# A post-norm decoder layer with a mixture of experts: the router work of batch 1 moved one or two expert tiles later

## The chip, the cores and the metric

The kernel runs on one core of a Trainium2 chip. The metric is the device time of one execution in microseconds (us), the median of three timed runs. Before the change it is 457.21 us (456.69 to 457.44).

## The reference

`x` is 2 x 512 tokens of width 128. Three residual blocks follow each other, each with a layer norm behind it; all arithmetic is float32.

```python
x = _layernorm(x + attn(x))            # 16 heads, differential attention, causal
x = _layernorm(x + xattn(x, ctx_768))  # 16 heads of 64, 154 context rows
x = _layernorm(x + ffn(x))             # mixture of 8 experts, top 2

def ffn(x):                            # xf is x as 1024 x 128
    probs = softmax(xf @ Wr + br)      # 8 experts
    topw, topi = top_k(probs, 2); topw /= topw.sum()
    c = zeros(1024, 8) with topw at topi
    # per expert e, F = 512:
    h = gelu(xf @ Wi_e + bi_e) * sigmoid(xf @ Wg_e + bg_e)
    r = xf + (h @ Wo_e + bo_e)
    y_e = (r - mean(r)) * rsqrt(var(r) + 1e-12) * g_e + b_e
    return sum_e c[:, e] * y_e
```

Only the two chosen experts of a token matter, so the kernel sorts the tokens by expert and computes only those.

## The kernel before, in words

All five engines run their own instruction lists, written out by hand; semaphores tie them together. The two attention blocks end near 310 us. The rest, which the change touches, is the expert stage.

**Tiles.** Each batch of 512 tokens has 1024 (token, expert) pairs; padded per expert they make at most 15 tiles of 128 rows. Batch 0 gives tiles 0 to 14, batch 1 tiles 15 to 29. For a batch the *router* does, in this order: transpose the second-norm output (`turn_x2`, `copy_x2T`), multiply it by the router weights (`logits`), softmax with the exponentials on ScalarE (`take_logits`, `gate_exponentials`), two arg-max rounds (`pick_first`, `pick_second`), a prefix product on TensorE that counts the tokens ahead of each token per expert (`prefix`), from it the row number of each pair (`take_slots`), and the map from tile to expert (`map_tiles`). GpSimd then scatters the rows into sorted order in memory (`scatter`, 8 indirect transfers, L866), and SyncE loads the sorted rows back (`load_rows`, L543 to L545). Batch 0's router runs in the cross-attention. Batch 1's router runs between the tiles of batch 0, and its rows are needed when tile 15 is turned.

**The loop.** In pass n TensorE does, in this order: the up projections of tile n (`up`, L1827 and L1830), the side work of the pass, the transpose of the rows of tile n+2 (`turn_rows_of`, L1811), the transposes of the hidden rows of tile n-1 (`turn_hidden`, L1843), in one early pass `turn_x2(1)` (L1681), and the down projection of tile n-2 (`down`, L1857 and L1861). Side work is `logits(1)` (L1691), `prefix(1)` (L1699 to L1705) and, in passes 9 to 12 and 18 to 21, work for the beta rows. R(n) below stands for the row transpose of pass n.

ScalarE in pass n: gelu and tanh of tile n (L730, L732), the high part of the rows of tile n+2 (`high_rows`, L723), the gate exponentials in one pass, the copy of the hidden transposes of tile n-1 (L739). The exponential and the gelu need different tables, which are loaded in between.

VectorE in pass n: `gated(n)` (L1234), `low_rows(n+2)` (L1226), then `take_logits` or `take_slots` where the pass has it, a step for the beta rows (`copy_gates` L1255, `add_beta` L1263), `take_down(n-2)` (L1245 to L1249, it ends with one tile's result in `z`), and behind it `pick_first`, `pick_second` or `map_tiles`.

SyncE stores each tile's `z` to memory (L552) in order of tiles. Behind the store of tile 4 (`ROWS_AFTER = 4`) it waits until all scatters of batch 1 have landed, then issues `load_rows(1)`, then goes on with the store of tile 5. `z` has four buffers (`Z_RING = 4`): `take_down(n)` waits until the store of tile n-4 has landed.

**Waits that matter.** R(n) waits until `low_rows(n+1)` is done (semaphore `x_low`), since the two share a pair of buffers. `prefix` and `logits` write a part of the bank that the row transposes write too, so the row transpose of the pass after `logits(1)` waits for VectorE's `take_logits(1)`, that of the pass after `prefix(1)` waits for `take_slots(1)`, and that of the pass after a beta step waits for VectorE's beta step (`side_taken(n - 3)` in `turn_rows_of`). `prefix(1)` waits for `pick_second(1)` (semaphore `both_ready`) and for `low_rows` of the row transpose before it.

Of the kernel before, what the change touches and what calls it, by code (L numbers as in the profile page):

```python
# [83 lines left out]
Z_RING = 4  # L84
SPLIT_ORDER = list(range(3, NE)) + [0, 1, 2]

LOGITS_TILE, PICK_TILES, SLOTS_TILE, TILE_MAP_TILE = 2, (3, 4), 5, 6
SCATTER_AFTER, ROWS_AFTER = 4, 4
BETA_TILES = [(9, 10, 11, 12), (18, 19, 20, 21)]
GATHER_AFTER, COMBINE_TILE = GT + 3, GT + 9  # L90
# [63 lines left out]
def decoder_layer(nc, A, out):  # L154
    ctx = ExitStack()
    with ctx:
# [408 lines left out]
        def _(act):  # L565
# [96 lines left out]
            def copy_x2T(b):  # L662

                act.wait_ge(S["x2T_ready"], b + 1)
                nc.scalar.copy(x2T[:, b * TB:(b + 1) * TB], bank[6 + b]).then_inc(S["x2T_copied"], 1)
# [16 lines left out]
            def gate_exponentials(b):  # L682

                own = slice(b * QT, (b + 1) * QT)
                act.wait_ge(S["gate_exp_in"], b + 1)
                nc.scalar.activation(gatew[:, 1, own, :], gatew[:, 0, own, :], ACT.Exp).then_inc(S["gate_exp"], 1)
# [31 lines left out]
            def high_rows(n):  # L718

                act.wait_ge(S["xT_ready"], n + 1)  # L720
                if n >= 2:
                    act.wait_ge(S["up_ready"], 2 * (n - 1))
                nc.scalar.copy(rows_T[:, n % 2, 0, :], bank[ROWS_T_BANK][:, P * (n % 2):P * (n % 2 + 1)]).then_inc(S["x_high"], 1)  # L723

            def activations(n):

                if n >= 2:
                    act.wait_ge(S["hidden_done"], n - 1)
                act.wait_ge(S["up_ready"], 2 * n + 1)
                nc.scalar.activation(gelu[:, n % 2, :], bank[UP_BANK[n % 2][0]], ACT.Gelu).then_inc(S["gelu_done"], 1)  # L730
                act.wait_ge(S["up_ready"], 2 * n + 2)
                nc.scalar.activation(gate[:, n % 2, :], bank[UP_BANK[n % 2][1]], ACT.Tanh, scale=0.5).then_inc(S["tanh_done"], 1)  # L732

            def copy_hidden(n):

                act.wait_ge(S["hT_ready"], n + 1)
                if n >= 2:
                    act.wait_ge(S["down_ready"], n - 1)
                nc.scalar.copy(hidden_T[:, n % 2, :, :],  # L739
                               bank[HIDDEN_BANK].rearrange("p (f s) -> p f s", f=FT)).then_inc(S["hT_copied"], 1)  # L740
# [3 lines left out]
            for n in range(TILES + 1):  # L744
                if n < TILES:
                    activations(n)
                if n + 2 < TILES:
                    high_rows(n + 2)
                if n == PICK_TILES[0]:
                    gate_exponentials(1)  # L750
                if n:
                    copy_hidden(n - 1)
                if n == 1:
                    copy_x2T(1)

            act.wait_ge(S["final_scales"], 1)
# [129 lines left out]
        def _(dve):  # L886
# [30 lines left out]
            def norm_roots(tiles):  # L917

                mv, _, v, y, tmp = norm_space(tiles)
                link(nc.vector.tensor_scalar(v, mv[:, :, 1], LN_EPS, None, ALU.add))  # L920
                rsqrt(y, v, tmp)
# [477 lines left out]
        def _(pe):  # L1399
# [7 lines left out]
            for b in range(NB):  # L1407
                for j in range(QT):
                    n = b * QT + j
# [268 lines left out]
            def turn_x2(b):  # L1678
                pe.wait_ge(S["x2_ready"], b + 1)
                for t in range(QT):  # L1680
                    ins = nc.tensor.transpose(bank[6 + b][:, t * P:(t + 1) * P], x2[:, QT * b + t, :], ident)  # L1681
                ins.then_inc(S["x2T_ready"], 1)
# [26 lines left out]
            for b in range(NB):  # L1709
# [40 lines left out]
                for t in range(QT):  # L1750
                    n = QT * b + t
# [35 lines left out]
            def side_work(n):  # L1787

                if n == LOGITS_TILE:
                    pe.wait_ge(S["x_low"], n + 2)  # L1790
                    logits(1)
                if n == SLOTS_TILE:
                    pe.wait_ge(S["x_low"], n + 2)
                    prefix(1)
                for b in range(NB):
                    if n in BETA_TILES[b]:
                        side_taken(n - 1)
                        pe.wait_ge(S["x_low"], n + 2)
                        step = BETA_TILES[b].index(n)
                        (turn_gates if step < 2 else beta_rows)(b, step % 2)  # L1800

            def turn_rows_of(n):

                b, t = divmod(n, GT)
                rows_ready(pe, n)
                if n:
                    pe.wait_ge(S["x_low"], n)
                else:
                    pe.wait_ge(S["xexp_done"], NB * XT)
                side_taken(n - 3)  # L1810
                nc.tensor.transpose(bank[ROWS_T_BANK][:, P * (n % 2):P * (n % 2 + 1)], slot_rows[b][:, t, :],  # L1811
                                    ident).then_inc(S["xT_ready"], 1)

            def up(n):

                b, t = divmod(n, GT)
                at = places_of[n] * (2 * F)
                pe.wait_ge(S["x_low"], n + 1)
                for m in range(2):
                    to = bank[UP_BANK[n % 2][m]]  # L1820
                    if n >= 2:
                        pe.wait_ge([S["gelu_done"], S["tanh_done"]][m], n - 1)
                    elif n == 1 or m:
                        pe.wait_ge(S["xnorm_done"], XOB * NT)
                    else:
                        pe.wait_ge(S["slots_ready"], 1)
                    nc.tensor.matmul(to, select[0:96, b, t:t + 1].broadcast_to([96, P]), expert_rows[:, m * F:(m + 1) * F],  # L1827
                                     start=True, stop=False)
                    for part, half in ((0, 0), (0, 1), (1, 0)):
                        ins = nc.tensor.matmul(to, rows_T[:, n % 2, half, :],  # L1830
                                               w_flat[:, bass.ds(at + (part * NE * 2 * F + m * F), F)],
                                               start=False, stop=(part == 1))
                    ins.then_inc(S["up_ready"], 1)

            def turn_hidden(n):

                pe.wait_ge(S["hidden_done"], n + 1)
                if n:
                    pe.wait_ge(S["hT_copied"], n)
                else:  # L1840
                    pe.wait_ge(S["xproj_taken"], NB)
                for f in range(FT):
                    ins = nc.tensor.transpose(bank[HIDDEN_BANK][:, f * P:(f + 1) * P], hidden[:, n % 2, f * P:(f + 1) * P], ident)  # L1843
                ins.then_inc(S["hT_ready"], 1)

            def down(n):

                b, t = divmod(n, GT)
                home = bank[DOWN_BANK[n % 2]]
                if n >= 2:  # L1850
                    pe.wait_ge(S["z_ready"], n - 1)
                elif n:
                    pe.wait_ge(S["x2T_copied"], NB)
                else:
                    pe.wait_ge(S["xtr_copied"], 2 * NT)
                    pe.wait_ge(S["wo_loaded"], 16 * 4)
                nc.tensor.matmul(home[:, 0:2 * D], select[0:96, b, t:t + 1].broadcast_to([96, P]), expert_rows[:, 2 * F:ER],  # L1857
                                 start=True, stop=False, skip_group_check=True)
                pe.wait_ge(S["hT_copied"], n + 1)
                for f in range(FT):  # L1860
                    ins = nc.tensor.matmul(home[:, 0:D], hidden_T[:, n % 2, f, :],  # L1861
                                           wo_flat[:, bass.ds(places_of[n] * (FT * D) + f * D, D)],
                                           start=False, stop=(f == FT - 1), skip_group_check=True)
                ins.then_inc(S["down_ready"], 1)
# [15 lines left out]
            def load_places(b):  # L1880

                pe.wait_ge(S["tiles_ready"], b + 1)
                words = [nc.tensor.value_load(tile_map[0:1, b, n:n + 1], min_val=0, max_val=NE ** DIGITS - 1) for n in range(2)]
                return [words[t // DIGITS] // NE ** (t % DIGITS) % NE for t in range(GT)]
# [10 lines left out]
            for n in range(TILES + 2):  # L1895
                if n == GT - 1:
                    places_of = places_of + load_places(1)
                if n < TILES:
                    up(n)
                side_work(n)  # L1900
                if n + 2 < TILES:
                    turn_rows_of(n + 2)
                if 1 <= n <= TILES:
                    turn_hidden(n - 1)
                if n == 1:
                    turn_x2(1)
                if n >= 2:
                    down(n - 2)
# [45 lines left out]
```

## Time and profile before

| | |
|---|---|
| timed runs, median (range) | 457.21 us (456.69 to 457.44) |
| profiled execution, its own time | 454.69 us |
| span in the profile, first to last instruction | 452.6 us |
| busy: TensorE (PE) | 402.4 us, 89% |
| busy: VectorE (DVE) | 307.8 us, 68% |
| busy: ScalarE (ACT) | 219.9 us, 49% |
| busy: GpSimd (POOL) | 106.5 us, 24% |
| mean granted TensorE clock | 0.964 |

The time minus the span is what lies around the program. In the rows further down PE is TensorE, PEld its weight loads, DVE VectorE, ACT ScalarE, POOL GpSimd, and SPq the queue of SyncE's transfers. L1234 is line 1234 of the kernel. The time of an instruction is its start in us from the span's start, then its duration. In brackets stands how long the engine sat idle before it and what released it. Instructions of one engine may overlap a little.

### The profile page before, as it was taken

Reading aid. Unit: us, or ns where it says so; the run is one execution under the profiler, and the core shown is the slowest. Engines: PE = TensorE matmul, PEld = TensorE weight load, DVE = VectorE, ACT = ScalarE, POOL = GpSimd, SP = SyncE. Lnnn points to the kernel's source line nnn. Section 1 sums busy time; section 2 is a strip of 40 time slices with the busy share of each in tenths; the row PEclk is TensorE's granted clock in tenths of the full one; section 3 lists DMA queues with packets and bytes.
Section 4 is the critical chain, followed back from the end, with each engine's and each line's share of the span. In section 5 each row is a group of like instructions: output and inputs, shape, how many; then the busy total and the mean of one; then the engine's idle time right before and its main releaser. Section 6 shows DMA issues by size and latency. Waiting matters only on the chain.

```text
span 452.6 us, 9351 instructions
## 1 busy us (share of the span) xinstructions
PE 402.4 (89%) x3499; PEld 310.5 (69%) x3520; DVE 307.8 (68%) x805; ACT 219.9 (49%) x423; POOL 106.5 (24%) x172
## 2 busy tenths in 40 slices
PE   6788999999999989999999899998889999999600
PEld 3465666666666667666999667996668788787500
DVE  7589888878788786644766355634686656559725
ACT  3623675665666667366122464224555555555300
POOL 8100424464456252000000000700006002400060
PEclk9799999999999999999999999999989999999955
DMA  5773243221001000300011120291001401200121
GB/s 151 239 236 67 57 121 117 67 87 34 26 28 43 9 3 2 106 1 1 1 46 48 46 94 1 90 280 44 7 14 58 114 23 32 53 19 19 29 66 29
DMA packets 37563, 28.38 MB, mean 63 GB/s; under 512 B 5936, under 2 KB 34456, under 8 KB 37520
## 3 DMA queue, kind: packets, MB, share of 16 engines
q1 hardware_dynamic: 35936, 25.28, 19.2%
q0 software_dynamic: 1024, 2.12, 1.7%
q8 instruction: 29, 0.48, 0.4%
q10 hardware_dynamic: 560, 0.40, 0.4%
q14 instruction: 14, 0.11, 0.1%
HBM read 17.92 MB, written 9.73 MB: 61 GB/s over the span
## 4 chain that ended last, share of the span: by engine, by line
PE 72%; DVE 16%; ACT 4%; issue 3%; DMA 2%; POOL 1%; POOLq 0%; SPq 0%; DVEq 0%; ACTq 0%
PE bank L1518 8%; DVE neg_max L1020 8%; PE duo L1470 6%; PE bank L1757 5%; PE bank L1503 5%; PE bank L1861 5%; PE duo L1757 4%; PE duo L1830 4%; PE duo L1674 3%; PE bank L1830 3%; PE duo L1843 2%; PE duo L1474 2%; PE duo L1620 2%; PE bank L1435 2%; PE duo L1572 2%
## 5 line engine op out<-in xcount | busy, mean ns | idle before, releaser
L654 ACT ACTIVATE probs<-bank 128x512 f32<-128x512 f32 x160 | 87.7, 599 | 47.6 <-PE bank L1503 46.7
L1020 DVE TENSOR_REDUCE neg_max<-duo 128x2 f32<-128x1024 f32 (+2 forms) x96 | 96.6, 1036 | 12.7 <-PE duo L1474 12.6
L846 POOL TENSOR_SCALAR_AFFINE_SELECT probs<-probs 128x512 f32<-128x512 f32 x64 | 40.6, 638 | 98.0 <-ACT probs L654 98.0
L866 POOL DMA_INDIRECT slots<-x_both,slots_i x16 | 16.2, 1010 | 150.1 <-DVE slots_i L1207 145.9
L1518 PE MATMUL bank<-probs,v_now 128*32 128x128 f32 (+2 forms) x896 | 41.3, 322 | 0.0
L1234 DVE SCALAR_TENSOR_TENSOR hidden<-gate,gelu 128x512 f32<-128x512 f32 x30 | 20.8, 692 | 27.3 <-ACT gate L732 27.1
L1116 DVE TENSOR_REDUCE xneg<-duo 128x3 f32<-128x462 f32 (+1 forms) x48 | 26.8, 581 | 14.0 <-PE duo L1622 13.6
L871 POOL DMA_INDIRECT gathered<-results,slots_i x16 | 15.5, 968 | 76.5 <-DMA results<-z 72.2
L1861 PE MATMUL bank<-wo_all,hidden_T 128*128 x240 | 32.4, 279 | 0.0
L1518 PEld LDWEIGHTS bank<-probs,v_now 128*32 128x32 f32 x896 | 23.8, 109 | 12.2 <-issue 6.2
L1861 PEld LDWEIGHTS bank<-wo_all,hidden_T 128*128 128x128 f32 x240 | 30.1, 196 | 0.4
L1757 PE MATMUL bank<-early,probs 128*128 128x65 f32 (+2 forms) x208 | 30.0, 284 | 0.0
L671 ACT COPY wkv<-bank 128x512 f32<-128x512 f32 x16 | 8.6, 589 | 43.9 <-PE bank L1666 43.9
L1830 PE MATMUL duo<-w_all,rows_T 128*128 x90 | 29.8, 459 | 0.0
L1474 PE MATMUL duo<-maskb,identb 128*128 128x128 bf16 (+2 forms) x176 | 29.8, 243 | 0.0
L1830 PE MATMUL bank<-w_all,rows_T 128*128 x90 | 29.7, 458 | 0.0
L1757 PEld LDWEIGHTS bank<-early,probs 128*128 128x128 f32 x208 | 27.3, 191 | 0.5
L1470 PE MATMUL duo<-x_both,stacks 128*128 128x128 bf16 (+3 forms) x120 | 23.8, 296 | 4.2 <-DVE neg_max L1020 2.7
L1470 PE MATMUL duo<-k_late,stacks 128*128 128x128 bf16 (+3 forms) x120 | 23.8, 296 | 3.5 <-DVE neg_max L1020 1.2
L1503 PE MATMUL bank<-stacks,k_late 128*128 128x128 bf16 (+2 forms) x224 | 26.6, 243 | 0.0
L1503 PE MATMUL bank<-stacks,x_both 128*128 128x128 bf16 (+2 forms) x224 | 25.5, 242 | 0.8 <-DVE fold L968 0.8
L1474 PEld LDWEIGHTS duo<-maskb,identb 128*128 128x128 bf16 x176 | 17.2, 98 | 12.1
(258 smaller groups left out, 845.9 us busy)
## 6 DMA issues: line engine op xcount, KB each, us to landing
v_all<-in_Wig SPq DMA_DIRECT2D x16, 256.0 KB, 3.0
stacks<-scratch SPq DMA_DIRECT2D x16, 128.0 KB, 2.1
wo_all<-in_Wo_e SPq DMA_DIRECT2D x4, 512.0 KB, 7.5
results<-z SPq DMA_DIRECT2D x30, 65.0 KB, 1.7
slots<-x SPq DMA_DIRECT2D x2, 960.0 KB, 5.0
scratch<-early SPq DMA_DIRECT2D x6, 256.0 KB, 3.9
scratch<-x SPq DMA_DIRECT2D x4, 256.0 KB, 2.5
x_both<-scratch SPq DMA_DIRECT2D x32, 32.0 KB, 1.8
```

The lines of the kernel that those rows point to most:

```text
L654: nc.scalar.activation(to, source, ACT.Exp).then_inc(S["exp_done"], 1)
L846: nc.gpsimd.affine_select(out=blocks, in_=blocks, compare_op=ALU.is_ge, fill=0.0, base=0, pattern=[[0, QT], [1, P]], channel_multiplier=-1 ...
L1020: nc.vector.tensor_reduce(neg_max[:, s % 2, heads[0]:heads[-1] + 1, qt], source, AX.X, ALU.max, negate=True).then_inc(S["slot_free"], 1)
L1116: nc.vector.tensor_reduce(xneg[:, t, HPC * c:HPC * c + w], bank[ring[m % QT_CHUNKS % len(ring)]][:, 0:w * KC].rearrange("p (h s) -> p h s" ...
L1234: nc.vector.scalar_tensor_tensor(out=hidden[:, n % 2, :], in0=gate[:, n % 2, :], scalar=1.0, in1=gelu[:, n % 2, :], op0=ALU.add, op1=ALU.m ...
L1470: nc.tensor.matmul(to[:, at:at + w], stacks[:, b, 0, qt * P:(qt + 1) * P], k_alone[b][:, h, 0:w], start=(at == 0), stop=False, skip_group_ ...
L1474: ins = nc.tensor.matmul(to, identb[:, :], maskb[:, :].unsqueeze(1).broadcast_to([P, each, P]), start=False, stop=True, skip_group_check=True)
L1503: ins = nc.tensor.matmul(to[:, at:at + k * P], k_alone[b][:, h, j * P:(j + 1) * P], stacks[:, b, 0, t * P:(t + k) * P], start=(at == 0), s ...
L1518: ins = nc.tensor.matmul(bank[6][32 * h:32 * h + 32, t * P:(t + k) * P], v_now[:, s % 2, j, h // 2, :], pr[s % 2][:, h, col:col + k * P], ...
L1757: ins = nc.tensor.matmul(bank[3 + c][:, at:at + 65 * heads], xprobs[:, tile, t * P:(t + 1) * P], vblock[:, NB - 1 - b, own:own + 65 * head ...
L1830: ins = nc.tensor.matmul(to, rows_T[:, n % 2, half, :], w_flat[:, bass.ds(at + (part * NE * 2 * F + m * F), F)], start=False, stop=(part = ...
L1861: ins = nc.tensor.matmul(home[:, 0:D], hidden_T[:, n % 2, f, :], wo_flat[:, bass.ds(places_of[n] * (FT * D) + f * D, D)], start=False, sto ...
```

## The change

Two edits. The constants that say in which pass a step of batch 1's router stands become later by one or two passes, and the pass of the second-norm transposes, a literal 1 until now, becomes a constant of value 2.

```diff
-LOGITS_TILE, PICK_TILES, SLOTS_TILE, TILE_MAP_TILE = 2, (3, 4), 5, 6
+X2T_TILE, LOGITS_TILE, PICK_TILES, SLOTS_TILE, TILE_MAP_TILE = 2, 3, (4, 5), 7, 8
...
                 if n:
                     copy_hidden(n - 1)
-                if n == 1:
+                if n == X2T_TILE:
                     copy_x2T(1)
...
                 if 1 <= n <= TILES:
                     turn_hidden(n - 1)
-                if n == 1:
+                if n == X2T_TILE:
                     turn_x2(1)
```

So `turn_x2(1)` goes from pass 1 to 2, `logits(1)` and `take_logits(1)` from 2 to 3, the gate exponentials and `pick_first(1)` from 3 to 4, `pick_second(1)` from 4 to 5, `prefix(1)` and `take_slots(1)` from 5 to 7, `map_tiles(1)` from 6 to 8. The waits of the row transposes on `take_logits(1)` and `take_slots(1)` go with them, to passes 4 and 8. Nothing is added or removed; `ROWS_AFTER`, `Z_RING` and the beta passes stay.

## Rows read from the trace of the kernel before

**Rows 1.** The page, part 4: shares of the chain that ended last, by engine.

```profile
PE 72%; DVE 16%; ACT 4%; issue 3%; DMA 2%; POOL 1%; POOLq 0%; SPq 0%; DVEq 0%; ACTq 0%
```

**Rows 2.** Timeline of PE: start, us, engine, line, operation, tiles, count, [idle before <-releaser].

```profile
316.71 0.61 PE L1843 MATMUL duo<-columns,hidden 128*128 128x128 f32 x4
319.29 0.66 PE L1681 MATMUL bank<-columns,x_both 128*128 128x128 f32 x4 [1.97 <-DVE x_both L927]
...
321.64 0.95 PE L1691 MATMUL duo<-columns,x_both 128*128 128x8 f32 x8
322.45 0.30 PE L1811 MATMUL duo<-columns,first_rows 128*128 128x128 f32 x1
...
325.89 0.27 PE L1811 MATMUL duo<-columns,first_rows 128*128 128x128 f32 x1
...
334.73 0.18 PE L1699 MATMUL duo<-both,tri_ones 128*128 128x32 bf16 x1 [1.87 <-DVE both L1181]
...
334.93 0.43 PE L1811 MATMUL duo<-columns,first_rows 128*128 128x128 f32 x1
...
340.00 0.27 PE L1811 MATMUL duo<-columns,first_rows 128*128 128x128 f32 x1
...
346.78 0.27 PE L1811 MATMUL duo<-columns,first_rows 128*128 128x128 f32 x1
```

**Rows 3.** Windows: stretch, sum, PE busy (instructions), granted clock, DMA share, GB/s.

```profile
318.00:318.50 0.50, 0.00 (x0) 1.00 0.00 0
...
335.00:335.50 0.50, 0.50 (x6) 0.50 0.00 0
```

**Rows 4.** Timeline of DVE, passes 1 to 7.

```profile
319.76 0.28 DVE L1226 TENSOR_TENSOR rows_T<-duo,rows_T 128x128 fp32r<-128x128 f32 x1
...
331.35 0.69 DVE L1234 SCALAR_TENSOR_TENSOR hidden<-gate,gelu 128x512 f32<-128x512 f32 x1 [0.61 <-ACT gate L732]
...
332.16 0.27 DVE L1245 SCALAR_TENSOR_TENSOR left<-first_rows,bank 128x128 f32<-128x128 f32 x1
...
333.28 0.18 DVE L1162 TENSOR_REDUCE v_now<-gatew 128x4 f32<-128x32 f32 x1
...
334.39 0.19 DVE L1181 TENSOR_TENSOR both<-gatew 128x32 bf16<-128x32 f32 x1
...
335.73 0.69 DVE L1234 SCALAR_TENSOR_TENSOR hidden<-gate,gelu 128x512 f32<-128x512 f32 x1
...
336.54 0.18 DVE L1195 TENSOR_TENSOR v_now<-duo,rows_bc 128x32 f32<-128x32 f32 x1
...
338.60 0.17 DVE L1207 CAST slots_i<-v_now 128x8 int32<-128x8 f32 x1
...
342.88 0.16 DVE L1211 TENSOR_TENSOR v_now<-v_now 128x8 f32<-128x8 f32 x1
...
344.36 0.69 DVE L1234 SCALAR_TENSOR_TENSOR hidden<-gate,gelu 128x512 f32<-128x512 f32 x1
```

**Rows 5.** Timeline of the SP queue, 338 to 361 us.

```profile
350.45 0.90 SPq L545 DMA_DIRECT2D late_rows<-slots  x2
351.40 5.92 SPq L552 DMA_DIRECT2D results<-z  x4
```

**Rows 6.** DMA issues, 351 to 352 us: count, KB each, us from issue to landing.

```profile
late_rows<-slots SPq DMA_DIRECT2D x1, 768.0 KB, 5.6
results<-z SPq DMA_DIRECT2D x1, 65.0 KB, 5.4
```

**Rows 7.** The page, part 6: the same for all stores of the run (median landing).

```profile
results<-z SPq DMA_DIRECT2D x30, 65.0 KB, 1.7
```

**Rows 8.** Timeline of DVE, passes 11 and 12.

```profile
359.93 0.29 DVE L1245 SCALAR_TENSOR_TENSOR left<-first_rows,bank 128x128 f32<-128x128 f32 x1 [0.49 <-PE bank L1861]
...
363.22 0.41 DVE L1263 TENSOR_TENSOR x_both<-x_both,duo 128x256 f32<-128x256 f32 x1
```

**Rows 9.** Timeline of PE, pass 13.

```profile
365.76 0.27 PE L1811 MATMUL duo<-columns,late_rows 128*128 128x128 f32 x1
```

## The prediction

> **What bounds the kernel now.** I read the chain of the page first: TensorE holds 72% of it [rows 1]. So the question in the expert stage is where TensorE stands still or runs slowly between 316 and 347 us, where all moved steps lie. The timeline of PE is read by the row transposes R(n), one per pass. Two plain passes, R(6) 340.00 to R(8) 346.78, take 3.39 us each, R(2) to R(3) 3.44 [rows 2]; I take 3.4. Three stretches stick out, all in [rows 2]:
> - pass 1: `turn_x2(1)` waits 1.97 us for VectorE's second norm.
> - R(3) 325.89 to R(5) 334.93 is 9.04 us, 2.24 more than two passes. In it lies the 1.87 us wait of `prefix(1)` for `pick_second(1)`.
> - R(5) to R(6) is 5.07 us, 1.67 more than a pass, with no wait. The windows tell why: from 335.0 the granted clock is 0.50, the 1.2 GHz level, right behind the 1.87 us wait, while it stayed at 1.00 in the 1.97 us wait of pass 1 [rows 3].
>
> Then I read VectorE for what must be done before each R(n), and the SP queue, because `take_slots(1)` starts the scatters on which SyncE's queue waits.
>
> **The change part by part.** Nothing is added, so each part is a wait removed or a wait that takes its place. I walk R(n) forward.
>
> *Passes 1 to 3, about 1.0 us gained.* `turn_x2(1)` no longer stands ahead of the up projection of tile 2, which runs at once. But R(2) waits for `low_rows(3)`, and that stands on VectorE behind the whole second norm, which no move touches: it ends at 319.76 + 0.28 = 320.04 [rows 4]. So R(2) comes at 320.1. Behind it pass 2 has the transposes for `turn_x2(1)` (row of 0.66 us, overlapped with what follows; I take 0.55) and pass 3 has the logits, 321.64 to 322.45 = 0.81 [rows 2]. R(3) = 320.1 + 3.44 + 0.55 + 0.81 = 324.9, against 325.89. The 1.97 us wait becomes one of about 1.1 us on `x_low`. If no step of pass 2 waited, the gain would be 2.1; it isn't below 0, as the same work waits for the same VectorE chain in either order. `take_logits(1)` ends early in pass 3 and R(4) doesn't wait: R(4) = 328.3.
>
> *The wait for the picks and the slow clock, 2.04 and 1.67 us removed.* Of the 2.24 us excess, 334.73 to 334.93 = 0.20 is the prefix product itself [rows 2], which only moves. The rest is gone if `both_ready` is early: VectorE needs 333.28 to 334.58 = 1.30 us from the start of `pick_second` to `both` [rows 4], and has a whole further pass now. With the wait goes its slow stretch, 1.67 us. If the clock fell all the same (next to rival B), the 1.67 would be lost.
>
> *Pass 7, 0.5 us given back.* ScalarE's table change and both picks now make VectorE late one pass later in the same way, so I shift before's events by R(4) after minus R(3) before = 2.41. In before VectorE was released from ScalarE at 331.35, worked without a gap and ended `low_rows(7)` at 336.54 [rows 4]. Shifted, `low_rows(8)` ends at 338.95. In before nobody felt this, as R(6) was held back by the other two losses. Now `prefix(1)` and R(7) wait for it; unhindered the prefix would start at 328.3 + 3 x 3.4 = 338.5. R(7) = 339.0 + 0.20 = 339.2. Bounds: 0 if VectorE is half a microsecond quicker, 1 if as much slower.
>
> *Pass 8, 0.55 us given back.* R(8) must wait for `take_slots(1)`. From 338.95 VectorE does `take_down(4)`, 332.16 to 333.28 = 1.12, `gated(7)` and `low_rows(9)`, 335.73 to 336.54 = 0.81, and `take_slots`, 336.54 to 338.77 = 2.23 [rows 4]: 343.1. Unhindered R(8) would come at 342.6. In before the same wait was covered: at 338.77 TensorE was still in its slow stretch and reached R(6) only at 340.00 [rows 2]. `map_tiles(1)`, 342.88 to 344.36 = 1.48 [rows 4], follows in pass 8 on VectorE; what it delays is `gated(9)`, whose result TensorE wants more than a pass later, so I cost it at nothing.
>
> At R(8): 346.78 - 343.15 = 3.6 us gained (1.0 + 2.04 + 1.67 - 0.5 - 0.55 = 3.66).
>
> *SyncE's queue, 1.4 us given back.* `take_slots(1)` ends 4.34 us later (343.1 against 338.77), so do the scatters and everything queued behind them on SyncE: `load_rows(1)`, issued at 350.45, goes to 354.8, the store of tile 5 from 351.40 to 355.7 [rows 5]. That store does not land in the 1.7 us of the other stores [rows 7] but 5.4 us after issue, with the 768 KB of sorted rows ahead of it in the queue (5.6) [rows 6]: 361.1. `take_down(9)` needs it, having the same `z` buffer. In before it landed at 356.8 and was needed at 359.93 [rows 8], hidden by 3.1 us; now it is needed at 359.93 - 3.6 = 356.3. So VectorE stands from 356.3 to 361.1. Queued behind it are `gated(12)`, `low_rows(14)` and `add_beta(0, 1)`, and R(13) waits for the last two: 361.1 + 1.12 + 0.81 + 0.41 [rows 4, 8] = 363.5. R(13) would be due at 365.76 - 3.6 = 362.1 [rows 9]. Loss 1.4. Bounds: at a landing of 1.7 us VectorE resumes at 357.4 and catches up, 0; with one more store of about 1 us ahead, 2.4. I take 5.4, the row of the same store in the same queue. The sorted rows themselves land some 5.6 us after their issue, in time for R(13).
>
> The Trainium skill, page "DMA: Bandwidth & Descriptors", section "Queues, rings and completion order", says that an issuing engine has one ring on each transfer engine, consumed in ring order. By that rule the store cannot overtake the load and the loss stays; by the usual landing of a store it would go. The trace agrees with the rule, 5.4 against 1.7.
>
> Behind R(13) VectorE catches up within two passes, and the loop, the gathers and the tail move as they are. Sum: 3.6 - 1.4 = 2.2 us. The profiled execution would go from 454.69 to 452.5, its span from 452.6 to 450.4. The timed runs' median lies 2.5 us above the profiled time, for which the trace gives no place; I subtract the same 2.2: 455.0.
>
> **The rivals.**
>
> A. *The store wait is hidden*: VectorE's hold at `take_down(9)` stays short, as the store lands soon or the scatters end earlier than shifted. For it: the 1.7 us of all other stores. Against it: [rows 6]. Gain 3.6, time 453.6.
>
> B. *The clock falls once*, at the 1.4 us wait of R(13) or at one of the smaller ones. For it: it fell behind 1.87 us. Against it: it didn't behind 1.97 us [rows 3], and all new waits are shorter. Price 1.67: gain 0.5, time 456.7.
>
> C. *Slower: the clock falls behind waits shorter than any of before.* TensorE gets four waits (1.1, 0.5, 0.55, 1.4) for two long ones. At 1.67 each the gain of 2.2 is used up from the second fall on; with three (R(2), the pair of passes 7 and 8, R(13)) it is -2.8: 460.0. Against it as for B.
>
> D. *The removed wait costs the timed runs less than it cost the profiled one*: without the fall behind `prefix(1)`, the 1.67 us of before are not there to win, though R(6) of before would then wait about 0.55 us for `take_slots(1)`. Gain 2.2 - 1.1 = 1.1, time 456.1. For it: the clock behaved differently behind two like waits. Against it: the timed runs are longer than the profiled one, not shorter.
>
> **How the numbers follow.** Forecast 0.50, A 0.17, B 0.13, C 0.06, D 0.08; the rest, 0.06, is for what I don't see. 0.2% is 0.9 us, about what a measurement of this kernel can tell from no change. Forecast, A and D, with a share of each falling short, give faster 0.74; B and the shortfalls same 0.18; C and part of the rest slower 0.08. The range goes from A with some 0.4 us more (453.2) to B (456.9 with its rounding); C is left out.
>
> **What would show it.** Right: no wait in front of L1681 and L1699 for the norm and the picks; R(2) near 320.1; 1.00 in the clock windows from 330 to 340; small waits ahead of L1699 and of the next pass's L1811; R(8) near 343.2; a VectorE gap of nearly 5 us ahead of `take_down(9)` ended by a store; a wait of about 1.4 us at R(13). Wrong: a clock of 0.50 anywhere from 318 to 366, no gap at `take_down(9)`, or a wait of `prefix(1)` for `both_ready`.

## The result and the profile after

The changed kernel takes 453.26 us in the median of seven runs (452.54 to 453.59), against 456.69 (454.74 to 457.44) for the kernel before in seven runs beside it, the three ahead of the prediction among them: ratio 0.994, 95% interval 0.9922 to 0.9958. In a second session it was 453.24 against 456.00, ratio 0.9945 (0.9926 to 0.9963). It is faster, by 2.8 to 3.4 us; 2.2 were forecast. The profiled execution moved less, from 454.69 to 453.15, its span from 452.6 to 451.1. That difference between the timed runs and the profile is taken up below.

The timeline of TensorE answers to [rows 2, 9], with the same columns. It reaches R(0) 0.35 us later than before (314.99 against 314.64), which has nothing to do with the change, as nothing ahead of R(0) is changed (over the twelve profiles R(0) lies between 313.98 and 315.18); times are compared with that taken off.

```profile
320.54 0.30 PE L1811 MATMUL duo<-columns,first_rows 128*128 128x128 f32 x1 [1.01 <-DVE rows_T L1226]
...
325.21 0.30 PE L1811 MATMUL duo<-columns,first_rows 128*128 128x128 f32 x1
...
332.06 0.27 PE L1811 MATMUL duo<-columns,first_rows 128*128 128x128 f32 x1
...
335.45 0.27 PE L1811 MATMUL duo<-columns,first_rows 128*128 128x128 f32 x1
...
339.44 0.19 PE L1699 MATMUL duo<-both,tri_ones 128*128 128x32 bf16 x1 [0.42 <-DVE rows_T L1226]
...
343.61 0.30 PE L1811 MATMUL duo<-columns,first_rows 128*128 128x128 f32 x1 [0.36 <-DVE slots_i L1207]
...
359.18 0.33 PE L1811 MATMUL duo<-columns,first_rows 128*128 128x128 f32 x1
...
363.45 0.30 PE L1811 MATMUL duo<-columns,late_rows 128*128 128x128 f32 x1 [0.66 <-DVE x_both L1263]
...
365.52 0.38 PE L1827 MATMUL duo<-expert_rows,select 96*128 96x512 bf16 x1 [0.31 <-DVE rows_T L1226]
...
367.46 0.27 PE L1811 MATMUL duo<-columns,late_rows 128*128 128x128 f32 x1
```

The two waits of nearly 2 us are gone. In their place stand R(2) waiting 1.01 us for `low_rows(3)`, the prefix 0.42 for `low_rows(8)`, R(8) 0.36 for the slots, R(13) 0.66 for a beta step, and the up projection of tile 14 0.31. R(5) to R(6), which took 5.07 us, takes 3.39, and the window that answers to the slow one of [rows 3] is at full clock:

```profile
335.00:335.50 0.50, 0.50 (x4) 1.00 0.00 0
```

VectorE (rows of passes 5 to 12, to be held against [rows 4, 8]) has `both` ready 2.1 us ahead of the prefix, and one large gap:

```profile
337.15 0.19 DVE L1181 TENSOR_TENSOR both<-gatew 128x32 bf16<-128x32 f32 x1
...
339.10 0.28 DVE L1226 TENSOR_TENSOR rows_T<-duo,rows_T 128x128 fp32r<-128x128 f32 x1
...
343.29 0.17 DVE L1207 CAST slots_i<-v_now 128x8 int32<-128x8 f32 x1
...
355.90 0.41 DVE L1263 TENSOR_TENSOR x_both<-x_both,duo 128x256 f32<-128x256 f32 x1
360.96 0.29 DVE L1245 SCALAR_TENSOR_TENSOR left<-first_rows,bank 128x128 f32<-128x128 f32 x1 [4.64 <-PE bank L1861]
...
362.69 0.28 DVE L1226 TENSOR_TENSOR rows_T<-duo,rows_T 128x128 fp32r<-128x128 f32 x1
```

The profile puts the 4.64 us down to a matmul. But `take_down(9)` waits for two things, the down projection and the store of the buffer, and that down projection, whose matmuls start at 355.71 and take 1.05 us together, was over at 356.8. (In after_again, further down, the profile itself names the store for the same gap.) What `take_down(9)` really lacked is in the SP queue and the DMA issues from 355 to 356 us, which answer to [rows 5, 6]: the store of tile 5 goes out at 355.86 and lands 5.0 us later, at 360.9.

```profile
354.92 0.90 SPq L545 DMA_DIRECT2D late_rows<-slots  x2
355.86 8.91 SPq L552 DMA_DIRECT2D results<-z  x6
```

```profile
late_rows<-slots SPq DMA_DIRECT2D x1, 768.0 KB, 5.2
...
results<-z SPq DMA_DIRECT2D x1, 65.0 KB, 5.0
```

### The profile page after: what moved, and what is told of

It reads as the page before. It is cut to its first block, busy times and chain, and to the rows that moved or that the text cites. A ratio compares the mean times of both kernels' runs of the same rounds, so it can differ in the third digit from the quotient of the medians.

```text
span 451.1 us, 9372 instructions
## 1 busy us (share of the span) xinstructions
PE 402.8 (89%) x3520; PEld 308.8 (68%) x3520; DVE 307.0 (68%) x805; ACT 220.3 (49%) x423; POOL 105.9 (23%) x172
## 4 chain that ended last, share of the span: by engine, by line
PE 56%; DVE 13%; issue 3%; ACT 2%; POOL 1%; DMA 1%; POOLq 0%; DVEq 0%; ACTq 0%
PE bank L1757 5%; PE bank L1518 5%; PE duo L1757 4%; PE bank L1861 4%; DVE neg_max L1020 3%; PE duo L1674 3%; PE duo L1830 3%; PE duo L1470 3%; PE bank L1503 3%; PE bank L1830 2%; PE duo L1620 2%; PE duo L1843 2%; PE duo L1572 2%; PE bank L1666 2%; PE duo L1726 1%
## 5 line engine op out<-in xcount | busy, mean ns | idle before, releaser
L1470 PE MATMUL duo<-x_both,stacks 128*128 128x512 bf16 (+3 forms) x128 | 25.5, 302 | 3.6 <-DVE neg_max L1020 2.4
L1470 PE MATMUL duo<-k_late,stacks 128*128 128x512 bf16 (+3 forms) x128 | 25.5, 301 | 2.7 <-DVE neg_max L1020 1.7
```

Of the source, the lines that this page charges most:

```text
L1470: nc.tensor.matmul(to[:, at:at + w], stacks[:, b, 0, qt * P:(qt + 1) * P], k_alone[b][:, h, 0:w], start=(at == 0), stop=False, skip_group_ ...
```

## The experiments

Ten more kernels were timed, the first two of them repeats, each beside the kernel before. The medians of before were 456.0 (first four), 456.0 (next four) and 455.6 (last two).

| kernel | median us | ratio to before (95%) |
|---|---|---|
| before_again | 455.98 | 0.9992 (0.9975 to 1.0009) |
| after_again | 453.24 | 0.9945 (0.9926 to 0.9963) |
| rows_after_8 | 451.64 | 0.9899 (0.9873 to 0.9925) |
| slots_only | 455.39 | 0.9992 (0.9973 to 1.0011) |
| x2t_back_rows_8 | 453.40 | 0.9944 (0.9924 to 0.9963) |
| slots_only_rows_8 | 452.68 | 0.9933 (0.9914 to 0.9952) |
| load_on_pool | 451.24 | 0.9894 (0.9872 to 0.9915) |
| pool_load_first | 455.59 | 1.0000 (0.9987 to 1.0013) |
| norm_later | 451.84 | 0.9906 (0.9886 to 0.9925) |
| norm_later_bank_6 | 450.54 | 0.9883 (0.9861 to 0.9905) |

### The clock: both kernels once more

**before_again**, no edit. 

> The kernel before, once more, to see the granted clock of each timed run. Theory (the clock falls behind one of the two long waits, or behind both): the timed runs spread over 2 to 3 us (454.7 to 457.4), and the slower ones have a lower mean clock; a second fall of the same length costs about 1.67 us and 0.004 of the mean clock (0.964 to 0.960). Rival (something outside TensorE varies): the clock is the same in all runs, 0.964, while the time varies.

Its profile (span 454.3, 1.7 more than the first) has two falls of the clock, one behind each long wait. First TensorE, then two windows:

```profile
319.14 0.66 PE L1681 MATMUL bank<-columns,x_both 128*128 128x128 f32 x4 [1.96 <-DVE x_both L927]
...
323.87 0.31 PE L1811 MATMUL duo<-columns,first_rows 128*128 128x128 f32 x1
...
336.16 0.18 PE L1699 MATMUL duo<-both,tri_ones 128*128 128x32 bf16 x1 [1.89 <-DVE both L1181]
```

```profile
320.00:320.50 0.50, 0.50 (x3) 0.50 0.00 0
```

```profile
338.00:338.50 0.50, 0.50 (x4) 0.50 0.00 0
```

R(1) to R(2) takes 7.44 us here and 5.87 in the first profile: the extra fall costs 1.57. The theory was half right. A fall behind the first wait comes in some executions and not in others, but the mean clock doesn't show it, as the rival had it: it was 0.964 or 0.965 in all runs, short or long, in this execution because the cold stretch near 20 us is shorter (a clock below full in the windows from 19.5 to 23.0 us, against 17.5 to 24.5). Only windows show it. One fall explains 1.6 of the 3 us by which timed runs of this kernel differ; the rest stays open.

**after_again**, no edit. 

> The changed kernel, beside the others on the same chip. Theory (no wait of it is long enough for the clock to fall): 452.5 to 453.6, within 1 us of each other, clock 0.970 to 0.972 in every run. Rival (the changed kernel is as variable as the one before and its first seven runs were lucky): a spread of 2 us or more, some runs at a clock below 0.968.

Five of eight runs lie between 452.87 and 453.27, three at 454.10, 454.34 and 455.26. The profile is of the longest, and it is rival B of the prediction: the store landed 6.2 us after issue, VectorE stood idle for 5.83 us ahead of `take_down(9)`, R(13) waited 1.85 us, and the clock fell behind that. VectorE, TensorE and a window:

```profile
362.10 0.29 DVE L1245 SCALAR_TENSOR_TENSOR left<-first_rows,bank 128x128 f32<-128x128 f32 x1 [5.83 <-DMA results<-z]
```

```profile
364.59 0.30 PE L1811 MATMUL duo<-columns,late_rows 128*128 128x128 f32 x1 [1.85 <-DVE x_both L1263]
...
369.75 0.27 PE L1811 MATMUL duo<-columns,late_rows 128*128 128x128 f32 x1
```

```profile
366.00:366.50 0.50, 0.50 (x4) 0.50 0.09 24
```

Pass 14 then takes 5.16 us in place of 4.01. So the theory that no wait of the changed kernel is long enough fell; it holds in most of its runs only.

### The store wait

**rows_after_8**, the changed kernel with SyncE's wait behind the store of tile 8.

```diff
-SCATTER_AFTER, ROWS_AFTER = 4, 4
+SCATTER_AFTER, ROWS_AFTER = 4, 8
```

> The changed kernel, with SyncE's wait for the scatters behind the store of tile 8 in place of tile 4. Theory (the stores of tiles 5 to 8 were held up and landed late, which cost TensorE 0.66 us at R(13) and 0.6 us in the pass behind it): no gap of 4.6 us ahead of take_down(9), no wait at R(13), pass 14 takes 3.4 us; 1.2 us less than the changed kernel, about 452.0. Rival (the end of the kernel hangs on VectorE and the gathers, so that a wait in the middle is made good later): the gap goes, the time stays at 453.2. Second rival (the sorted rows now land too late for tile 15): a new wait at R(13) on the rows.

451.64, against 453.24 for the changed kernel in the same session: 1.6 us. TensorE and VectorE:

```profile
362.70 0.27 PE L1811 MATMUL duo<-columns,late_rows 128*128 128x128 f32 x1
...
366.11 0.27 PE L1811 MATMUL duo<-columns,late_rows 128*128 128x128 f32 x1
```

```profile
361.05 0.29 DVE L1245 SCALAR_TENSOR_TENSOR left<-first_rows,bank 128x128 f32<-128x128 f32 x1 [0.49 <-PE bank L1861]
```

R(13) doesn't wait, pass 14 takes 3.41 us, VectorE's gap is 0.49. The cost of the held-up stores is shown, and both rivals fall. The load is issued at the same time as in the changed kernel, and the first store behind it, that of tile 9, goes out at 358.12, 2.7 us after the 768 KB. It lands 2.5 us later, at 360.6; the load lands at 360.4. The DMA issues from 358.0 to 358.4 us:

```profile
results<-z SPq DMA_DIRECT2D x1, 65.0 KB, 2.5
```

**load_on_pool**, the changed kernel with the load of the sorted rows on GpSimd's queue. SyncE still waits for the scatters at the same place.

```diff
 sp.wait_ge(scattered[b], 16 * 2 * QT)
+if b:
+    return
...
+pool.wait_ge(scattered[1], 16 * 2 * QT)
+pool.wait_ge(S["xpv_ready"], NT * XOB)
+for n, own in enumerate((slice(0, FIRST_ROWS), slice(FIRST_ROWS, GT))):
+    pool.dma_start(slot_rows[1][:, own, :], ...)
```

> The changed kernel with the same wait for the scatters on SyncE behind tile 4, but the load of the sorted rows is issued by GpSimd, on its own queue, behind that wait. Theory (ring order: the store of tile 5 landed 5 us late as the load stood ahead of it in one queue): the store is issued at the same time, near 355, lands in about 2 us, the gap ahead of take_down(9) shrinks to 1 us or less, no wait at R(13): about 452.0. Rival (the 16 transfer engines are full with the load, whichever queue it comes from): the store lands in 4 to 5 us again, the gap and the wait stay: 453.2.

451.24, near the theory's 452.0, but the trace says why it does not count for the theory. The SP queue from 354 to 355 us, GpSimd, and the DMA issues of that window:

```profile
354.71 0.32 SPq L554 DMA_DIRECT2D results<-z  x1
```

```profile
354.94 1.91 POOL L884 DMA_DIRECT2D late_rows<-slots  x2 [1.55 <-DMA slots<-x_both,slots_i]
```

```profile
late_rows<-slots POOLq DMA_DIRECT2D x1, 192.0 KB, 4.5
results<-z SPq DMA_DIRECT2D x1, 65.0 KB, 1.8
```

The store of tile 5 went out 0.23 us *ahead* of the load. Three more, issued from 355.07 to 356.02 while GpSimd was still issuing the load, took 2.4 to 4.1 us. A store at 357.88, behind the load on the other queue, took 5.8 us. So the queue and the order of issue had to be told apart.

**pool_load_first**, the same, but SyncE also waits until GpSimd has issued the load.

```diff
 if b:
+    sp.wait_ge(S["rows_issued"], 1)
     return
...
+nc.gpsimd.memset(mark[:, :], 0.0).then_inc(S["rows_issued"], 1)
```

> As load_on_pool, but SyncE waits until GpSimd has issued both parts of the load before it issues the store of tile 5; in load_on_pool that store went out 0.23 us ahead of the load and landed in 1.8 us, so that run does not tell the queue from the order of issue. Theory of the prediction (one queue in ring order): on another queue than the load the store lands in about 2 us, near 359, and R(13) waits little or not at all: 451.5 to 452. Rival (the load fills all 16 transfer engines, and what is issued behind it waits from any queue, as the store at 357.88 there did with 5.8 us): it lands with the load near 363, VectorE stands some 7 us, R(13) waits 2 us or more: 453.5 to 455.5, the upper end where the clock falls behind that wait.

455.59: the rival. SP queue from 354 to 357 us, the DMA issues there, VectorE, TensorE:

```profile
356.92 0.32 SPq L556 DMA_DIRECT2D results<-z  x1
```

```profile
late_rows<-slots POOLq DMA_DIRECT2D x1, 768.0 KB, 6.1
...
results<-z SPq DMA_DIRECT2D x1, 65.0 KB, 5.0
```

```profile
362.00 0.29 DVE L1255 SCALAR_TENSOR_TENSOR left<-first_rows,bank 128x128 f32<-128x128 f32 x1 [6.05 <-DMA results<-z]
```

```profile
364.49 0.30 PE L1821 MATMUL duo<-columns,late_rows 128*128 128x128 f32 x1 [2.07 <-DVE x_both L1273]
```

The store lands at 361.9, at the end of the load from the other queue. A wait of 2.07 us at R(13) with a fall of the clock behind it (0.50 from 365.6 to 368.9) eats the whole gain of the change. Part of that wait comes from the edit itself, as the store now goes out 1.1 us later than in the changed kernel (356.92 against 355.86). For the landing of the store it makes no difference which queue the load is in; what was issued first does.

### The two halves of the change

**slots_only**, the kernel before with the prefix, slots and map moved and nothing else.

```diff
-LOGITS_TILE, PICK_TILES, SLOTS_TILE, TILE_MAP_TILE = 2, (3, 4), 5, 6
+LOGITS_TILE, PICK_TILES, SLOTS_TILE, TILE_MAP_TILE = 2, (3, 4), 7, 8
```

> The kernel before, with prefix(1) and take_slots(1) moved from pass 5 to 7 and map_tiles(1) from 6 to 8, and nothing else. Theory: the 1.87 us wait for the picks and the slow clock behind it go as in the changed kernel, 3.7 us; the 1.97 us wait in pass 1 stays (1.0 lost against the changed kernel), the wait of pass 7 (0.42) goes since the picks are done a pass earlier; the store wait stays. So 0.6 us above the changed kernel, 453.9, and 1.7 more in runs in which the clock falls behind the 1.97 us wait. Rival (the move of the second-norm transposes brings most of the gain): near the kernel before, 456.

455.39, no clear difference from before, a miss of 1.5 us. TensorE and a window of its profile, in which the clock fell behind the first wait (0.50 from 320.2 to 323.6 us):

```profile
319.27 0.66 PE L1681 MATMUL bank<-columns,x_both 128*128 128x128 f32 x4 [1.95 <-DVE x_both L927]
...
338.31 0.30 PE L1811 MATMUL duo<-columns,first_rows 128*128 128x128 f32 x1 [0.51 <-DVE rows_T L1226]
...
361.37 0.33 PE L1811 MATMUL duo<-columns,first_rows 128*128 128x128 f32 x1
...
366.02 0.30 PE L1811 MATMUL duo<-columns,late_rows 128*128 128x128 f32 x1 [1.04 <-DVE x_both L1263]
...
370.07 0.27 PE L1811 MATMUL duo<-columns,late_rows 128*128 128x128 f32 x1
```

```profile
321.00:321.50 0.50, 0.50 (x3) 0.50 0.00 0
```

The wait for the picks is gone, yet the fall in pass 1 and the store wait, 1.04 us here, with 4.05 us for pass 14, take back what it gave. VectorE's lateness did not go either: it makes R(6) wait 0.51 us, a pass earlier than in the changed kernel. By the medians the rival was nearer than the theory, for moving the transposes as well brings the other 2.2 us (455.39 to 453.24). In the profiles R(0) to R(3) takes 12.82 us here and 10.22 in the changed kernel, 1.0 for the shorter wait and 1.6 for the fall.

**slots_only_rows_8** is the same with `ROWS_AFTER = 8`. 

> The kernel before with prefix(1) and take_slots(1) in pass 7, map_tiles(1) in pass 8, and SyncE's wait behind tile 8. Theory (the same store wait as in the changed kernel is part of why slots_only came out at 455.4): the gap at take_down(9) and the wait at R(13) go, 1.6 us less than slots_only, 453.8, some 1.5 to 2 us less than the kernel before. Rival (slots_only lost its gain elsewhere): 455.

452.68, 2.7 us less than slots_only and 3.4 less than before, which was 456.0 in both sessions. The theory had 1.6 less. TensorE, R(12) and R(14):

```profile
359.93 0.33 PE L1811 MATMUL duo<-columns,first_rows 128*128 128x128 f32 x1
...
366.80 0.27 PE L1811 MATMUL duo<-columns,late_rows 128*128 128x128 f32 x1
```

The two passes take 6.87 us here and 8.70 in slots_only, so the store wait is 1.8 us of the difference. Here the clock did not fall behind the 1.97 us wait of pass 1. That may be the rest, but one profile of each doesn't show how often it falls in the timed runs.

**x2t_back_rows_8** is rows_after_8 with the second-norm transposes back in pass 1.

```diff
-X2T_TILE, LOGITS_TILE, PICK_TILES, SLOTS_TILE, TILE_MAP_TILE = 2, 3, (4, 5), 7, 8
+X2T_TILE, LOGITS_TILE, PICK_TILES, SLOTS_TILE, TILE_MAP_TILE = 1, 3, (4, 5), 7, 8
```

> The changed kernel with SyncE's wait behind tile 8 (451.64), and turn_x2(1) put back to pass 1; the other steps stay at their new passes. Theory (the move of turn_x2 turned a wait of 1.97 us in pass 1 into one of 1.0 us at R(2), and the clock falls behind the longer one in some runs): 1.0 us more, 452.6, and 1.6 on top, 454.2, in runs whose clock falls near 320. Rival (VectorE's norm sets R(3) in either order): 451.6.

453.40, 1.8 more than rows_after_8 in the session before. Its six runs go from 452.27 to 454.23. The profile is of a run at 452.36; in it the clock did not fall, and the move back costs 0.82 us between R(0) and R(3). TensorE and a window:

```profile
319.22 0.66 PE L1681 MATMUL bank<-columns,x_both 128*128 128x128 f32 x4 [1.96 <-DVE x_both L927]
...
325.76 0.30 PE L1811 MATMUL duo<-columns,first_rows 128*128 128x128 f32 x1
```

```profile
321.00:321.50 0.50, 0.50 (x4) 1.00 0.00 0
```

So moving the transposes is worth 0.8 us in the stage, and about as much again in the median of the timed runs. That the second part is the clock is likely from the spread of the runs; a profile of one of the longer ones was not taken.

### Faster versions

**norm_later** takes VectorE's norm out of the way of R(2).

```diff
-norm_roots(QT)
-normalise(x2[:, QT:NT, :], x2[:, QT:NT, :], QT)...
 for n in range(1, TILES + 2):
     ...
     if n + 2 < TILES:
         low_rows(n + 2)
+    if n == 1:
+        norm_roots(QT)
+        normalise(x2[:, QT:NT, :], x2[:, QT:NT, :], QT)...
```

with the steps at 3, 4, (5, 6), 8, 9 and `ROWS_AFTER = 8`. 

> A version meant to be faster: SyncE's wait behind tile 8, and on VectorE the roots and scaling of the second norm of batch 1 behind gated(1) and low_rows(3), with all of the router's steps one more pass later (3, 4, (5, 6), 8, 9). Theory (R(2) waited 1.0 us for low_rows(3) only because the norm stood ahead of it on VectorE): the wait at R(2) goes, 450.6. Rival (the norm now holds up gated(2) and low_rows(4), and the wait moves to R(3)): 451.6. Second rival (the scatters come a pass later, and the sorted rows are late for tile 15): a wait at R(13), 452 or more.

451.84, no better than rows_after_8. It is near the first rival's number, but not at the place that the rival named: R(2) no longer waits, and the down projection of tile 1 does, for ScalarE's copy out of the bank that the second-norm transposes share with it:

```profile
324.92 0.28 PE L1858 MATMUL bank<-expert_rows,select 96*128 96x256 bf16 x1 [0.84 <-ACT x_both L665]
```

**norm_later_bank_6** puts these transposes into the other bank of the pair (`bank[6]` in place of `bank[6 + b]`, with `turn_x2(1)` waiting for `z_ready` and `down(2)` for the copy). 

> As norm_later, where R(2) no longer waited but down(1) waited 0.84 us for ScalarE's copy of the second-norm transposes, as both use the same bank; here the transposes go to the other bank, which the down projection wants a pass later. Theory (that wait is what took the gain of norm_later): it goes, 0.8 us less, 451.0, less than rows_after_8 as well. Rival (VectorE is the bound from pass 3 to 8, and the wait turns up again at prefix(1) or R(9)): 451.8.

450.54 (449.76 to 451.60), 5.1 us less than before in the same session. It has the lowest median, but its interval overlaps those of rows_after_8 and load_on_pool. The profiles agree with a gain of 0.8 us: R(0) to R(13) takes 46.95 us here, 47.75 in norm_later and 47.82 in rows_after_8. The wait of 0.84 is gone; what is left in front of the prefix and of the pass behind it is 0.68 and 0.27 us:

```profile
341.25 0.19 PE L1702 MATMUL duo<-both,tri_ones 128*128 128x32 bf16 x1 [0.68 <-DVE rows_T L1226]
...
345.33 0.38 PE L1872 MATMUL duo<-columns,v_now 128*8 128x128 f32 x2 [0.27 <-DVE slots_i L1207]
```

## Why the prediction was right, step by step

| step | predicted us | profile us |
|---|---|---|
| passes 1 to 3 | +1.0 | +1.03 |
| wait for the picks, R(3) to R(5) | +2.24, less 0.20 of work that moves | +2.19, less 0.2 |
| slow clock, R(5) to R(6) | +1.67 | +1.68 |
| pass 7 on `low_rows(8)` | -0.5 | -0.6 (4.20 less 3.4 and the prefix) |
| pass 8 on the slots | -0.55 | -0.56 (3.96 less 3.4) |
| gain at R(8) | 3.6 | 3.52 |
| R(13) on the store | -1.4 | -0.82 |
| pass 14 | 0 | -0.60 |

The rest of the way to the span's 1.5 us is the later start, 0.35, and 0.2 behind R(14).

- **The path up to R(8)** came out within 0.1 us in each step. What made that possible is that each new wait was found from the rows of before: for each R(n), when does VectorE finish what it needs, if its list is walked on from the new place. The idle of the two small waits is 0.42 and 0.36 us; the passes lose 0.56 to 0.6, since idle counts from the end of the matmul before, and a matmul that need not wait starts some 0.16 us ahead of that end (R(6) starts at 335.45, while the up projection ahead of it, 334.56 + 1.05, ends at 335.61).
- **The store wait** was right in its mechanism and in its sum, 1.42 against 1.4, and wrong in its parts. R(13) lost 0.82: the store landed after 5.0 us and not 5.4, and R(13) was due later. Pass 14 then took 4.01 us in place of the 3.4 of a plain pass [rows 2], which I had not foreseen. The prediction priced it at nothing ("the loop, the gathers and the tail move as they are"), so that the sum agrees is luck. It is a consequence of the wait, for it is gone in rows_after_8, and in slots_only it comes back with it. The profile puts the 0.31 us of idle in it down to VectorE's `low_rows` at 364.95, that of tile 15. By the program the up projection of tile 14 waits only for that of tile 14, which was done at 362.97 (the row of 362.69 above), 2.5 us before it ran. So VectorE is not what it lacked, and the mechanism stays open: in that pass TensorE reads the tile map of batch 1 into registers, and a late start on that is one way; it was not tried by itself.
- **The cause of the late landing** was argued too narrowly. I put it on the order within one queue, with the Trainium skill's rule of rings beside it. pool_load_first shows 5.0 us from another queue than the load's, so a separate queue does not help. The same section of the Trainium skill ("DMA: Bandwidth & Descriptors", "Queues, rings and completion order") also says that a later transfer in a ring may finish its write before an earlier one, so ring order alone does not hold the store back, and that the signal of a finished transfer is ordered behind every earlier write of that transfer engine, whatever queue it came from. The trace agrees with the second: the store lands at 361.9, the 768 KB of the other queue, issued near 355.7, at about 361.8. No run here separates this from plain sharing of the engines.
- **From the profile to the median** the step failed. I carried the 2.5 us by which the timed runs of before lay above its profile over to the changed kernel, whose timed runs lie only 0.1 above its own. The likely reason is that the profile of before is of one of its shortest executions: before_again shows a second fall of the clock, 1.57 us, behind the wait that did not cause one there. I had priced this as rival D with the opposite sign. The other error has the other sign, for the profiled execution took 453.15 and not 452.5. So 455.0 was missed by 1.7 us, and 453.26 lies 0.06 above the lower end of the range. Without the second error it would have come out near 452.6, below it: the steps in the stage were foreseen, but that the median kept inside the range is luck. Rival B did happen (after_again), in at most three of the 15 timed runs of the changed kernel.
- **Rival A** (the store wait hidden) did not come about by itself, though its 453.6 is close to the median: the profile shows the gap of 4.64 us and the wait at R(13). rows_after_8 makes it true by moving one constant and measures it at 1.6 us.

## What to carry to other kernels

When a step is put later, follow what it starts, down to the last queue that waits in order behind it: here the cost of the move was 1.6 us of held-up stores, and it is undone by placing the in-order wait behind the work that doesn't need it. Before a wait of an in-order engine is taken away, walk the engine that feeds it forward, because the next wait may stand close behind, here with 0.42 and 0.36 us of idle. And take more than one profile where the clock can fall: a wait of nearly 2 us may cost its own length in one execution and nearly twice that in the next.

## What was not expected of the hardware

- Whether the clock falls behind a wait of nearly 2 us differs from one execution to the next. In seven profiled executions there were nine waits of 1.85 to 2.07 us in the expert stage: the one of 1.95 to 1.97 us in pass 1 caused a fall in two of five, those of 1.87 and 1.89 at the prefix in both, those of 1.85 and 2.07 at R(13) in both. Behind waits of 1.09 us and less there, in all twelve profiles, none was seen. Each of the six falls lasted 3.4 us and cost 1.0 to 1.7.
- The same 65 KB store took 1.7 us as a rule, 1.8 when issued 0.23 us ahead of a load of 960 KB, and 5.0 to 6.2 as the first store 0.5 to 1.2 us behind the load's larger part (five runs). In rows_after_8, issued 2.7 us behind that part, it took 2.5. In all six of these runs it landed 0.1 to 1.0 us after the load did, whenever it was issued.
